# A decoder step of an LSTM with its forget gate split off and its cell state computed by a scan

**Profile.** One profiled execution on the slowest core, in us unless ns is written; L12 is line 12 of the kernel. 1 busy time (PEld: TensorE's weight loads), 2 busy tenths in 40 slices (PEclk: granted clock), 3 DMA queues, 4 the chain that ended last, 5 costly groups with the idle time before them and its releaser, 6 DMA issues.

```text
span 711.5 us, 29259 instructions
## 1 busy us (share of the span) xinstructions
PE 554.8 (78%) x10362; PEld 459.8 (65%) x10362; DVE 505.7 (71%) x3823; ACT 308.6 (43%) x1942; POOL 79.3 (11%) x275
## 2 busy tenths in 40 slices
PE   6998999878888888888886577777777777777774
PEld 5766878767777777777765455555555555555553
DVE  5787898997777877777776556555655555555667
ACT  3676554555555555555553233333333333333331
POOL 7674011000000000000000010011011011011000
PEclk9997555555555555555555555555555555555555
DMA  8990000000000000000000000000000000000000
GB/s 334 393 398 14 3 4 2 4 3 4 2 1 0 0 0 0 0 0 0 0 2 2 2 1 1 0 0 0 0 0 0 0 0 0 0 0 0 1 1 24
DMA packets 5844, 21.34 MB, mean 30 GB/s; under 512 B 2641, under 2 KB 2771, under 8 KB 3734
## 3 DMA queue, kind: packets, MB, share of 16 engines
q1 hardware_dynamic: 4214, 19.79, 7.1%
q0 software_dynamic: 768, 0.53, 0.3%
q10 hardware_dynamic: 800, 0.20, 0.1%
HBM read 19.99 MB, written 0.39 MB: 29 GB/s over the span
## 4 chain that ended last, share of the span: by engine, by line
DVE 35%; PE 33%; ACT 17%; issue 8%; POOL 5%; DMA 1%; DVEq 0%; ACTq 0%; POOLq 0%
PE zA L518 17%; ACT p_x L1114 11%; DVE prod L1496 8%; DVE G L1502 8%; DVE ha L1515 6%; ACT G L1106 6%; PE p_a L518 5%; DVE H L1516 4%; DVE hb L1521 4%; PE p_b L518 3%; PE p_x L518 3%; DVE dec_sub L1527 2%; POOL emb L407 2%; PE p_t L518 2%; PE p_small L518 2%
## 5 line engine op out<-in xcount | busy, mean ns | idle before, releaser
L1114 ACT ACTIVATE p_x<-G 128x8 f32<-128x8 f32 x576 | 104.1, 181 | 218.0 <-DVE G L1502 218.0
L1496 DVE SCALAR_TENSOR_TENSOR prod<-G 128x16 f32<-128x16 f32 x576 | 101.2, 176 | 75.1 <-ACT G L1106 72.3
L1106 ACT ACTIVATE G<-zA 128x24 f32<-128x24 f32 x384 | 73.1, 190 | 142.6 <-PE zA L518 141.9
L1515 DVE TENSOR_TENSOR ha<-osc,p_x 128x8 f16<-128x8 f32 x384 | 62.3, 162 | 50.2 <-ACT p_x L1114 48.1
L1502 DVE SCALAR_TENSOR_TENSOR G<-prod 128x8 f32<-128x8 f32 x576 | 96.0, 167 | 0.0
L518 PE MATMUL zA<-dec_sub,Ua 128*128 128x8 f16 x576 | 56.8, 175 | 47.5 <-DVE dec_sub L1527 47.2
L518 PEld LDWEIGHTS zA<-dec_sub,Ua 128*128 128x128 f16 x576 | 40.5, 104 | 75.0 <-DVE dec_sub L1527 73.8
L518 PE MATMUL zA<-ha,Ua 128*128 128x8 f16 x573 | 56.6, 175 | 24.9 <-DVE ha L1515 22.9
L518 PE MATMUL p_a<-ha,Ua 128*128 128x8 f16 x573 | 56.4, 174 | 22.8 <-DVE ha L1515 21.6
L518 PE MATMUL zA<-zcs,ident 128*128 128x24 f16 x384 | 44.3, 192 | 37.6 <-ACT G L1106 36.6
L1527 DVE TENSOR_TENSOR dec_sub<-osc,p_x 128x8 f16<-128x8 f32 x192 | 32.5, 169 | 47.3 <-ACT p_x L1114 47.3
(11 more groups left out here) (311 smaller groups left out, 1945.0 us busy)
## 6 DMA issues: line engine op xcount, KB each, us to landing
X<-xg SPq DMA_DIRECT2D x8, 1024.0 KB, 12.7
XT<-xt SPq DMA_DIRECT2D x8, 1024.0 KB, 14.2
ca<-packa SPq DMA_DIRECT2D x2, 512.0 KB, 15.0
ca<-packa SPq DMA_DIRECT2D x1, 768.0 KB, 15.2
ca<-packa SPq DMA_DIRECT2D x1, 264.5 KB, 3.0
emb<-table,hidx POOLq DMA_INDIRECT x16, 6.3
ca<-packa SPq DMA_DIRECT2D x1, 221.5 KB, 15.3
out<-fin SPq DMA_DIRECT2D x2, 96.0 KB, 1.9
```

The source lines that it names most:

```text
L1106: act.activation(G[d][:, par, 1:4, :], z_bank[d][:, zp * 3 * B:(zp + 1) * 3 * B].rearrange("p (g b) -> p g b", g=3), ACT.Tanh, scale=Z_ACT ...
L1114: act.activation(tc[d] if out is None else out, G[d][:, 1 - par, 0, :], ACT.Tanh, scale=0.5).then_inc(L["tanhc"][d], 1)
L1496: v.scalar_tensor_tensor(prod[d][:, :, :], G[d][:, par, 2:4, :], 1.0, G[d][:, par, 0:2, :], ALU.add, ALU.mult).then_inc(L["prod"][d], 1)
L1515: v.tensor_tensor(ha[d][:, :], osc[d][:, :], tc[d], ALU.mult).then_inc(L["ha"][d], 1)
```

**Old kernel.**

| what | before |
|---|---|
| time, median of 3 runs (713.27 to 715.03) | 713.45 us |
| the profiled execution's own time | 713.28 us |
| its span in the profile | 711.5 us |
| mean granted TensorE clock, share of full speed | 0.544 |
| busy share: TensorE, VectorE, ScalarE | 78%, 71%, 43% |
| shares of the chain that ended last: VectorE, TensorE, ScalarE, issue | 35%, 33%, 17%, 8% |
| ScalarE `G<-zA` starts in the chain, steps without a feed-forward matmul | 545.88, 547.48, 549.07 us |
| the same, steps with one | 550.66, 552.26, 553.85 us |
| the same, step with the matmul into `p_small` | 541.07, 542.70 us |

**Computes.**

```python
def step(carry, xw):
    h, c = carry
    z = xw + h @ U                       # h: 8 x 128, U: 128 x 512
    i, f, g, o = jnp.split(z, 4, axis=-1)
    i = jax.nn.sigmoid(i)
    f = jax.nn.sigmoid(f)
    g = jnp.tanh(g)
    o = jax.nn.sigmoid(o)
    c = f * c + i * g
    h = o * jnp.tanh(c)
    return ((h, c), h)
...
dec = _lstm(rep @ Wd + bd, Ud, return_sequences=True)
```

**Change tried.** Four things change in the decoder. The forget gate is seeded and summed in `p_small[:, 0:8]`, a bank of its own; its matmuls come first in the step, and its tanh is an instruction of its own ahead of that of the two other gates. VectorE keeps half of the cell (`cell_half`) and multiplies it by (f + 1) in a separate instruction that needs only the forget gate. The new cell comes from one scan of 24 columns, three per batch element: `out[j] = cell_mul[j] * out[j-1] + cell_add[j]` with multipliers 0, tanh of one gate and tanh of the other, and addends 1, 1 and the kept cell, so that the third column holds (i + 1) g + kept. The operand of the scan for the hidden state, `dec_mul`, moves from PSUM to SBUF. One feed-forward product (`center`) moves from `p_small` to `p_t`. The encoder is as before.

```diff
-        dec_mul = p_x[0][:, 2 * B:5 * B]
+        dec_mul = mul_state[:, :]
...
-            def seed(rows, t):
+            def seed(rows, t, n):
+                if n is not None:
+                    pe.wait_ge(D1["fgate"], n)
+                for part in range(2):
+                    mm(p_small[:, 0:B], ident16[:, :], rows(part)[:, B:2 * B], start=(part == 0))
                 pe.wait_ge(L["gates"][0], t + 1)
                 for part in range(2):
                     mm(zA[:, 0:24], ident16[:, :], rows(part)[:, 0:24], start=(part == 0))
...
+                def gate(g):
+                    return z(g, d, par) if h_high is None or g != 1 else p_small[:, 0:B]
...
-                for g in range(4 if h_high is None else 3):
+                for g in range(4) if h_high is None else (1, 0, 2):
                     high(g)
                 pe.wait_ge(L["hb"][d], t + 1)
-                for g in range(3):
+                if h_high is not None:
+                    low(1).then_inc(D1["zf"], 1)
+                for g in range(3) if h_high is None else (0, 2):
                     last = low(g)
                 last.then_inc(L["zgfi"][d], 1)
...
-                    mm(p_small[:, 0:CC], Bc("center"), h2[:, :]).then_inc(S["fcen"], 1)
+                    mm(p_t[:, CC:2 * CC], Bc("center"), h2[:, :]).then_inc(S["fcen"], 1)
...
+            def dec_step(n):
+                t = n + T
+                act.wait_ge(D1["zf"], n + 1)
+                act.activation(f_gate[:, :], p_small[:, 0:B], ACT.Tanh, scale=Z_ACT).then_inc(D1["fgate"], 1)
+                act.wait_ge(L["zgfi"][0], t + 1)
+                act.activation(cell_mul[:, :].rearrange("p (b k) -> p k b", k=3)[:, 2:0:-1, :],
+                               zA[:, 0:3 * B].rearrange("p (g b) -> p g b", g=3)[:, ::2, :], ACT.Tanh,
+                               scale=Z_ACT).then_inc(L["gates"][0], 1)
+                act.wait_ge(L["zo"][0], t + 1)
+                act.wait_ge(L["hfull"][0], t)
+                act.activation(dec_o, zB[:, 0:B], ACT.Tanh, scale=Z_ACT).then_inc(L["ogate"][0], 1)
+                act.wait_ge(L["cell"][0], t + 1)
+                act.activation(dec_tc, third(cell_out[:, :], 2), ACT.Tanh, scale=0.5).then_inc(L["tanhc"][0], 1)
...
+            def decoder_cell(n, t):
+                v.wait_ge(D1["half"], n + 1)
+                v.wait_ge(D1["fgate"], n + 1)
+                v.scalar_tensor_tensor(third(cell_add[:, :], 2), f_gate[:, :], 1.0, cell_half[:, :], ALU.add,
+                                       ALU.mult).then_inc(D1["kept"], 1)
+                v.wait_ge(L["gates"][0], t + 2)
+                v.wait_ge(D1["kept"], n + 1)
+                v.tensor_tensor_scan(cell_out[:, :], cell_mul[:, :], cell_add[:, :], 0.0, ALU.mult,
+                                     ALU.add).then_inc(L["cell"][0], 1)
+
+            def decoder_half(n, t):
+                v.wait_ge(L["cell"][0], t + 1)
+                v.tensor_scalar(cell_half[:, :], third(cell_out[:, :], 2), 0.5, None, ALU.mult).then_inc(D1["half"], 1)
...
-                    products(0, t, u % 2)
+                    decoder_cell(k * CH_T + u, t)
                     scaled_o(0, t, u % 2, dec_o)
-                    cell(0, t, u % 2)
+                    decoder_half(k * CH_T + u, t)
                     decoder_state(t)
                     decoder_full(h_out)
```

More of the change, by code:

```diff
@@ L182, in build @@
         dec_out = sb("dec_out", [128, 3 * B], F16)
+        cell_mul, cell_add, cell_out = [sb(n, [128, 3 * B]) for n in ("cell_mul", "cell_add", "cell_out")]
+        mul_state = sb("mul_state", [128, 3 * B])
+        f_gate, cell_half = [sb(n, [128, B]) for n in ("f_gate", "cell_half")]
         zc = sb("zc", [128, 32])
@@ L222, in build @@
             "zgfi zo gates ogate prod cell osc tanhc ha hfull hb".split())}
+        D1 = {n: sem(f"s_dec_{n}") for n in "zf fgate kept half".split()}
         S = {n: sem("s_" + n) for n in (
@@ L819, in recur @@
             def recur(d, net, t, par, h_high=None, h_low=None):
+                def gate(g):
+                    return z(g, d, par) if h_high is None or g != 1 else p_small[:, 0:B]
                 def high(g):
                     for part in (Ua, Ul):
-                        mm(z(g, d, par), U(part, net, g), ha[d][:, :] if h_high is None else h_high, start=False)
+                        mm(gate(g), U(part, net, g), ha[d][:, :] if h_high is None else h_high, start=False)
                 def low(g):
-                    return mm(z(g, d, par), U(Ua, net, g), hb[d][:, :] if h_low is None else h_low, start=False)
+                    return mm(gate(g), U(Ua, net, g), hb[d][:, :] if h_low is None else h_low, start=False)
                 pe.wait_ge(L["ha"][d], t + 1)
-                for g in range(4 if h_high is None else 3):
+                for g in range(4) if h_high is None else (1, 0, 2):
                     high(g)
                 pe.wait_ge(L["hb"][d], t + 1)
-                for g in range(3):
+                if h_high is not None:
+                    low(1).then_inc(D1["zf"], 1)
+                for g in range(3) if h_high is None else (0, 2):
                     last = low(g)
@@ L927, in dec_body @@
                 for u in range(CH_T):
-                    seed(lambda part: zcs[part][:, :], k * CH_T + (T + u))
+                    first = isinstance(k, int) and k == 0 and u == 0
+                    seed(lambda part: zcs[part][:, :], k * CH_T + (T + u), None if first else k * CH_T + u)
                     if behind:
@@ L942, in rival_weights @@
                 pe.wait_ge(S["wrow"], landed)
+                pe.wait_ge(S["cenc"], CHUNKS - 1)
                 for b in range(B):
@@ L1102, in beside, with step @@
                         act.activation(sqT[:, c * CC:c * CC + CC], p_t[0:D, 0:CC], ACT.Square).then_inc(S["sq"], 1)
-            def step(d, t, par, zp, out=None):
+            def dec_step(n):
[11 more added lines that the diff above has]
+                act.activation(dec_tc, third(cell_out[:, :], 2), ACT.Tanh, scale=0.5).then_inc(L["tanhc"][0], 1)
+            def step(d, t, par, zp):
                 act.wait_ge(L["zgfi"][d], t + 1)
@@ L1108, in step @@
                 act.wait_ge(L["zo"][d], t + 1)
-                if out is not None:
-                    act.wait_ge(L["hfull"][d], t)
-                act.activation(G[d][:, par, 4, :] if out is None else dec_o, o_bank[d][:, zp * B:(zp + 1) * B], ACT.Tanh,
+                act.activation(G[d][:, par, 4, :], o_bank[d][:, zp * B:(zp + 1) * B], ACT.Tanh,
                                scale=Z_ACT).then_inc(L["ogate"][d], 1)
                 act.wait_ge(L["cell"][d], t + 1)
-                act.activation(tc[d] if out is None else out, G[d][:, 1 - par, 0, :], ACT.Tanh, scale=0.5).then_inc(L["tanhc"][d], 1)
+                act.activation(tc[d], G[d][:, 1 - par, 0, :], ACT.Tanh, scale=0.5).then_inc(L["tanhc"][d], 1)
             def enc_body(c, extra=None):
@@ L1131, in mlp @@
                     act.wait_ge(S["fcen"], k + 1)
-                    act.activation(sq[:, :], p_small[0:D, 0:CC], ACT.Square).then_inc(S["fsq"], 1)
-                    act.copy(cen[:, :], p_small[0:D, 0:CC]).then_inc(S["cenc"], 1)
+                    act.activation(sq[:, :], p_t[0:D, CC:2 * CC], ACT.Square).then_inc(S["fsq"], 1)
+                    act.copy(cen[:, :], p_t[0:D, CC:2 * CC]).then_inc(S["cenc"], 1)
                 elif u == 9:
@@ L1148, in dec_body @@
                 for u in range(CH_T):
-                    step(0, k * CH_T + (T + u), u % 2, 0, dec_tc)
+                    dec_step(k * CH_T + u)
                     if behind:
@@ L1569, in _ @@
                                    ALU.add).then_inc(S["zc"], 1)
-            v.memset(G[0][:, 0, 0, :], 0.0).then_inc(S["zc"], 1)
+            v.memset(cell_half[:, :], 0.0).then_inc(D1["half"], 1)
+            v.memset(cell_mul[:, :], 0.0).then_inc(S["zc"], 1)
+            v.memset(cell_add[:, :], 1.0).then_inc(S["zc"], 1)
             v.memset(dec_ha, 0.0).then_inc(S["zc"], 1)
@@ L1575, in _ @@
             v.memset(dec_mul, 0.0).then_inc(S["zc"], 1)
-            v.wait_ge(S["zc"], 7)
+            v.wait_ge(S["zc"], 8)
             v.tensor_copy(zcs[0][:, :], zc[:, :]).then_inc(S["zcs"], 1)
```

**Effect.** New time over old: 1.0374, so slower.

| | before | after |
|---|---|---|
| time, median | 713.36 us (713.17 to 715.03) | 740.34 us (740.25 to 741.46) |
| ratio, 95% interval | | 1.0374 (1.0357 to 1.0391) |
| span of the profiled execution | 711.5 us | 738.5 us |
| mean granted TensorE clock, share of full speed | 0.544 | 0.542 |

The change costs 27.0 us, 0.14 us for each of the 192 decoder steps. The prediction was 707.5 us.

The account below looks back on a forecast made before the run. The prediction took the decoder's ring of dependent small instructions, about 1.60 us a step, as the bound. Saving 0.65 - 0.06 = 0.59 against 0.63 us, 0.04 a step, made 7.7 us, cut to 6: 707.5 us, range 702 to 714.

Parts of the forecast that it names:

- The ring is what counts, 1.60 us a step: Decoder: dependent small instructions take about 1.60 us a step, no engine is full, and only shortening that chain counts.
- The forget gate's tanh starts two matmuls, 0.06 us, early: Decoder step: with only its own low matmul ahead, this tanh starts about 0.06 us before the old gate tanh.
- From there to the tanh of the cell 0.65 us: From forget gate's tanh start: tanh 0.17, hand-over 0.03, kept cell to scan 0.21, scan 0.21, hand-over 0.03 us.
- The move of the multipliers to SBUF costs nothing: Operand of the scan for the hidden state, moved from PSUM: the prediction's sum has no term for it.
- A feed-forward matmul behind the seeds takes back 0.02 us in seven of 16 steps: TensorE: seeds come 0.03 us later; where a 0.63 us matmul follows, 0.02 us is given, leaving 6 of 7.7 us.
- The way to a slower time: the forget gate finds no lead, 719 us: Both sums finish nearly together; ring loses about 0.03 us a step; slower by over 0.3% had chance 0.14.
- the 0.04 that were forecast: Tanh of the cell starts 0.59 instead of 0.63 us after the old gate time, 0.04 us a step.
- the 6 us of gain: Whole run: 7.7 us over 192 steps, less what steps with a feed-forward matmul lose, leaves 6 us.

**Why the prediction was wrong.**

**The outcome.** The kernel became 27.0 us slower (740.34 against 713.36 us) and not 6 us faster. The main cause is where two waits stand in VectorE's queue, not the new arithmetic. In front of the kept cell and in front of the scan, the wait that ends last was written second and became a semaphore instruction of its own. On the ring that makes a hand-over of 0.10 us out of one of 0.03 (medians of the trace, from the end of one instruction to the start of the next). With the waits put right, that is with each pair in the other order and all of them counted by the same step number, the same arithmetic took 715.83 us; the loss fell from 3.7% to 0.2% (ratios of 1.0374 and 1.0018 to the kernel before). In the kernel before, which has nothing of the change, reversing one such pair cost 13.85 us, 0.07 us a step.

The chain of waits of the changed kernel shows the place by its source line; L1554 is the wait for the forget gate, L1555 the kept cell (`cell_add`), L1132 the tanh of the cell and L1571 the product for the hidden state (`dec_sub`):

```profile
572.26 0.18 ACT f_gate L1123
572.45 0.03 issue
572.48 0.02 DVEq L1554
572.50 0.04 issue
572.54 0.18 DVE cell_add L1555
...
573.06 0.22 ACT mul_state L1132
573.28 0.02 issue
573.30 0.18 DVE dec_sub L1571
```

In these lines 0.02 us pass from ScalarE to `dec_sub` (573.28 to 573.30) and 0.09 from ScalarE to `cell_add` (572.45 to 572.54), with the entry of L1554 between. Both VectorE instructions have two waits. In front of `dec_sub` the one that ends last was written first. The Trainium skill, Perfetto Trace Analysis, section Identifying Dependency Chains, says that an instruction that waits for several engines may have EventSemaphore instructions put ahead of it for the further conditions. The traces agree: the second wait of each pair is such an instruction. It lasts 21 ns, and where its wait ended last on the ring it cost 0.07 us.

**Step by step.**

- *The ring is what counts, 1.60 us a step.* Right. The step became 1.74 us, and 192 x 0.14 us is the 27 us.
- *The forget gate's tanh starts two matmuls, 0.06 us, early.* Right: 0.22 us after the first low-part matmul (Ua times the second part of the hidden state) instead of 0.28. With the forget gate put last the same kernel took 12.2 us more, 0.063 us a step.
- *From there to the tanh of the cell 0.65 us.* This step failed: it was 0.80. The sum had 0.03 us for the hand-over from ScalarE and 0.21 us from the kept cell to the scan, both read from instructions of the kernel before that have a single wait, which sits on the instruction itself; that the new ones have two waits each had no term. The measured terms were 0.10 and 0.28 us. With the waits put right, the 0.65 us was met (0.657 in the median of that trace).
- *The move of the multipliers to SBUF costs nothing.* The sum had no term for it, and gave no reason: a second step that failed. ScalarE's tanh of the cell went from 0.181 to 0.213 us, and that move alone, in the kernel before, cost 7.0 us. The Trainium skill, ScalarE: Activation LUTs, in its section Step-by-step: what each stage is for, says that ScalarE writes PSUM faster than SBUF; the two durations agree for this shape.
- *A feed-forward matmul behind the seeds takes back 0.02 us in seven of 16 steps.* Not seen: with the waits put right, a step with such a matmul took 1.60 us (560.17 to 561.77 in its chain), as one without did.
- *The way to a slower time: the forget gate finds no lead, 719 us.* A slower time came, but not by this way: the lead was there.

**Where the gain went.** The medians of the traces' decoder steps, kernel before and kernel with the waits put right: from the first low-part matmul to the first tanh 0.279 and 0.223 us (the lead, -0.056); from there to the tanh of the cell 0.633 and 0.657 (+0.024); from that to `dec_sub` 0.213 and 0.246 (+0.033); from `dec_sub` to the scan behind it 0.204 and 0.210 (+0.006). A step is 1.593 and 1.600 us long. The 0.007 us between them make 1.3 us over 192 steps, and 1.1 us were measured (715.83 against 714.73 for the runs of the kernel before beside it). So the part that the change was to shorten, from the low-part matmul to the tanh of the cell, became 0.032 us shorter, not far from the 0.04 that were forecast, and the 0.039 us behind it took it all; they fit the 7.0 us (0.036 us a step) that the move to SBUF cost by itself. Against the kernel with the forget gate last (0.288 us) the lead is a little larger, 0.065 us, as the 12.2 us say. With the waits put right the change is about even; the 6 us of gain were not there.

**What misled on the way.** Changing the order of the waits alone gave 728.6 us, and so only 11.7 of the 27 us came back. In the loop, where counts are held in registers, the addition for the second count then stood behind the wait for the kept cell and took 40 ns with its own hand-overs, 0.30 us from the kept cell to the scan. In the unrolled steps of the same run, where counts are constants, that was 0.20 us and the step 1.60. Changing only the waits at the scan gave 740.96 us, no gain at all, for that reason.

**What to carry to other kernels.**

Before an instruction is put on a dependent ring, count its waits: on VectorE here the wait written first was carried by the instruction, a second one became an instruction of its own, and the wait that ends last belongs on the instruction (0.07 us a step for each pair the wrong way round). In a loop, look too for register additions between a wait and its user, and let waits that stand together share one count. Compare the loop's steps with the unrolled ones of the same run: what differs is the queue, not the arithmetic.

**What the runs showed of the hardware that was not expected.**

- A semaphore instruction of 21 ns lengthened a hand-over from 0.03 to 0.10 us: in the chain 0.03 us pass ahead of it and 0.04 behind it. A register addition of 40 ns at such a place made 0.30 us out of 0.20 from the start of the kept cell to that of the scan.
- ScalarE's tanh of 128x8 from SBUF lasted 0.181 us into PSUM and 0.213 into SBUF; from PSUM into SBUF the forget gate's took 0.177, and the output gate's 0.181, where it had taken 0.173 into PSUM. So the slow case here is SBUF to SBUF.
